# A fused linear-attention and FFN layer: order of the last tiles, filler work on TensorE, and the place of four weight transposes

### Which function is being tuned?

```python
def reference(x, W_attn, b_attn, W_proj, b_proj, weight, bias):   # x: 8 x 1024 x 512, f32
    h = layernorm(x)
    q, k, v = split(h @ W_attn + b_attn)             # 16 heads of 32
    q, k = elu(q) + 1, elu(k) + 1
    # causal linear attention along the 1024 tokens of a batch
    kv, ksum = running sums of k v^T and of k
    y = (q kv) / (q ksum + 1e-6)
    x = x + y @ W_proj + b_proj
    h = layernorm(x)
    # FFN: h and weight clipped to +-448, rounded to fp8 (e4m3), product as f16
    return x + (fp8(h) @ fp8(weight).T) + bias
```

### What was edited?

On TensorE, eight transposes of the identity (into a part of the score bank that nobody reads any more) stand between the transposes of tile 62 and of tile 63. On ScalarE, the copy of an FFN result out of its bank, which stood at the end of steps 60 to 62, stands in the following step behind the copy of y's transpose. On VectorE, the last tile's half of the normalisation comes ahead of the residual sum of tile 61. On the sync engine, two of the four transposes of the FFN weight are issued at the start of step 1 and two at the old place.

```diff
@@ tensor
+            def warm(times):
+                pe.wait_ge(s_ident, 2)
+                for _ in range(times):
+                    e.transpose(S[:, 0, 0:P], ident[:, :], ident[:, :])
...
                 if n == NT:
                     ffn(n - 3)
                     t2(n - 2)
+                    pe.wait_ge(s_y, NT)
+                    warm(8)
                     last_t2()
                     ffn(n - 2)
                     last_ffn()
@@ scalar
                     ahead(chunks(n)[0])
                     if tail(n - 1):
                         t_y(n - 1)
+                        ffn(n - 3)
                     if tail(n):
                         t2(n - 2)
...
-                if 2 <= n <= NT:
+                if 2 <= n <= NT and not (n < NT - 1 and tail(n)):
                     ffn(n - 2)
@@ vector
                 if n == NT:
+                    last_norm()
                     ffn(n - 3)
-                    last_norm()
                     last_t2()
@@ sync
+            def t_wf(f):
+                sp.wait_ge(s_wfd, 4 + f)
+                e.dma_start(wft[:, :, f * P:(f + 1) * P], w_b[:, f, :], transpose=True).then_inc(s_wft, 16)
...
+                if n == 1:
+                    t_wf(0)
+                    t_wf(1)
                 if n + 2 < NT:
                     t_k(n + 2)
                 if n % 4 < 3 and n + 8 < NT:
                     t1(n + 8)
                 if n == 1:
                     t_y(n)
-                    for f in range(4):
-                        sp.wait_ge(s_wfd, 4 + f)
-                        e.dma_start(wft[:, :, f * P:(f + 1) * P], w_b[:, f, :], transpose=True).then_inc(s_wft, 16)
+                    t_wf(2)
+                    t_wf(3)
```

### Where does the old version spend its time?

How to read it: one execution, slowest core, us unless ns; L and a number is a source line. 1 busy time by engine, 2 the same in 40 slices (tenths; PEclk the granted TensorE clock), 3 DMA queues, 4 the chain that set the end, 5 groups by cost and what they waited for, 6 DMA issues and landing times.

```text
span 951.8 us, 44822 instructions
## 1 busy us (share of the span) xinstructions
PE 924.0 (97%) x19524; PEld 490.8 (52%) x19524; DVE 733.6 (77%) x1404; ACT 746.2 (78%) x1358; POOL 642.0 (67%) x713
## 2 busy tenths in 40 slices
PE   5998999999999999999999999999999999999896
PEld 2454555555555555555555555555555555555454
DVE  6998879787787777778687677768778687776796
ACT  5787687877878788787878878788787968878773
POOL 5659777766767677676676677676676776754533
PEclk9999999999999999999999999999999999999999
DMA  7925464566564555566455556555446466453331
GB/s 266 144 49 116 92 119 102 97 119 97 97 119 106 96 110 112 89 112 114 89 110 118 85 109 114 105 94 124 89 100 124 96 97 119 85 91 70 64 75 51
DMA packets 252036, 99.12 MB, mean 104 GB/s; under 512 B 232384, under 2 KB 232640, under 8 KB 251840
## 3 DMA queue, kind: packets, MB, share of 16 engines
q1 hardware_dynamic: 251840, 96.25, 52.7%
HBM read 22.81 MB, written 16.78 MB: 42 GB/s over the span
## 4 chain that ended last, share of the span: by engine, by line
PE 89%; DVE 3%; POOL 3%; issue 2%; ACT 2%; SPq 1%; DMA 1%; POOLq 0%; ACTq 0%; DVEq 0%
PE R L235 76%; PE S L235 13%; DVE raw L730 1%; SPq L1269 1%; POOL st L1020 1%; POOL xn L1022 1%; ACT raw L469 0%; POOL xs L1067 0%; DVE v L719 0%; PE R L239 0%; DVE st L691 0%; POOL raw L1053 0%; DMA x2t<-x2b 0%; ACT ktok L469 0%; DMA xs<-in_L_attn_x 0%
## 5 line engine op out<-in xcount | busy, mean ns | idle before, releaser
L235 PE MATMUL R<-xt,wh 128*128 128x512 f16 x1024 | 306.3, 381 | 2.4 <-ACT wh L469 2.4
L707 DVE SCALAR_TENSOR_TENSOR qk<-qk,rel 128x512 f32<-128x512 f32 x128 | 113.0, 885 | 117.6 <-ACT rel L481 117.5
L469 ACT ACTIVATE raw<-qk 64x512 f32<-64x512 f32 x256 | 160.8, 628 | 50.4 <-PE S L235 47.2
L235 PE MATMUL R<-xt,wl 128*128 128x512 f16 x512 | 193.6, 379 | 0.0
L1074 POOL TENSOR_TENSOR yhl<-y,yhl 128x512 f16<-128x512 f32 x60 | 70.1, 1168 | 147.9 <-ACT yhl L469 147.8
L235 PE MATMUL R<-wh,xt 128*128 128x512 f16 x512 | 158.0, 379 | 0.0
L235 PEld LDWEIGHTS R<-xt,wh 128*128 128x128 f16 x1024 | 96.7, 98 | 116.3 <-DVE xt L873 2.6
L730 DVE TENSOR_TENSOR raw<-S,causal 64x1024 f32<-64x1024 f32 x128 | 155.8, 1217 | 0.9
L1020 POOL TENSOR_TENSOR st<-st,half 128x1 f32<-128x1 f32 x127 | 93.3, 735 | 91.3 <-DVE st L696 90.5
L235 PE MATMUL R<-wph,yt 128*128 128x512 f16 (+1 forms) x520 | 133.2, 379 | 4.1 <-ACT yt L469 2.2
L478 ACT ACTIVATE qk<-R,bqk,wm 128x512 f32<-128x512 f32 x128 | 98.9, 773 | 34.4 <-PE R L235 33.7
(11 more groups left out here) (106 smaller groups left out, 1414.5 us busy)
## 6 DMA issues: line engine op xcount, KB each, us to landing
xs<-in_L_attn_x SPq DMA_DIRECT2D x64, 256.0 KB, 3.2
out<-xs SPq DMA_DIRECT2D x63, 256.0 KB, 2.6
raw<-in_L_attn_W_attn SPq DMA_DIRECT2D x3, 1024.0 KB, 10.3
xs<-in_L_attn_W_proj SPq DMA_DIRECT2D x4, 256.0 KB
raw<-in_L_ffn_weight SPq DMA_DIRECT2D x1, 1024.0 KB, 17.3
raw<-raw SPq DMA_TRANSPOSE x63, 3.5
x2t<-x2b SPq DMA_TRANSPOSE x62, 2.5
xt<-xnhl SPq DMA_TRANSPOSE x60, 3.2
```

Of the source, the lines that this page charges most:

```text
L235: return e.matmul(out, a, b, start=start, stop=stop, skip_group_check=True)
L469: return e.activation(out, in_, ACT.Copy, **more)
L707: e.scalar_tensor_tensor(qk[j % 2][:, i, :], qk[j % 2][:, i, :], 1.0, rel[:, (u - 1) % 2, :], ALU.min, ALU.add).then_inc(s_phi, 1)
```

### What were the times without the change?

| what | value |
|---|---|
| median of 3 runs | 953.29 us (951.97 to 955.04) |
| profiled execution, its own time | 953.48 us |
| its span | 951.8 us |
| TensorE matmul busy | 924.0 us, 97% |
| VectorE / ScalarE / GpSimd busy | 77% / 78% / 67% |
| TensorE busy from 75 to 80, 85 to 90, 90 to 95 us | 3.90, 4.26, 3.18 of 5 us |
| TensorE busy from 940 to 945 us | 2.64 of 5 us, granted clock 0.93 |
| GpSimd's power for the tile before the last (same shape as the last tile's) | 0.55 us |

### What was expected?

TensorE was taken to bound the kernel, busy for 97% of the span. Gains of 2.5 (start), 0.45 (GpSimd's power) and 1.2 (clock), less 0.7 (tail), made 3.4 us: 949.9 us, range 948.2 to 952.2.

### What happened to the run time?

The kernel needs nearly the same time, 0.42% less.

The changed kernel takes 950.20 us (median of 7, 948.85 to 951.65); the kernel before takes 953.52 us (median of 7, 951.97 to 955.99). The ratio is 0.9958, 95% interval 0.9943 to 0.9973: 4.0 us faster by the ratio, 3.3 by the medians.

A forecast was written before the change was run, and what follows sets the result against it.

The forecast's parts named there:

- the largest term: Start: two of four FFN weight transposes issued earlier, so TensorE stops waiting for tile 0's x2 transpose; about 2.5 us gained.
- the size of the loss: Tail: VectorE's residual sum waits for ScalarE's moved FFN copy; 0.5 to 0.9 us lost after slack, 0.7 in the sum.
- lands before TensorE asks for it: Start: tile 0's x2 transpose, issued 2.5 to 3 us earlier, arrives before TensorE needs it, removing a 2.56 us wait.
- None given back: After the start: the gain of about 2.5 us stays whole, since the engines behind have slack.
- y's copy came no earlier: Tail, next step: no gain for y's copy, as the earlier tile's FFN copy leaves 2.02 us idle for ScalarE's busy stretch.
- The power on GpSimd: End: run without the residual sum beside it, it takes about 0.55 us instead of 1.00; gain 0.45 us.
- The clock: End: eight transposes fill TensorE's gap and hold the clock; last matmuls need about half, VectorE then limits; 1.2 us, 70%.

### Why was the prediction right, and where a step of it missed?

The forecast was 949.9 us, as a sum of 2.5 us from the start, 0.45 and 1.2 from the end, less 0.7 in the last steps. The measured median is 950.20 us, down from 953.52. The direction and the total held; the reason given for the largest term and the size of the loss were off. That the total came so near is in part luck: in the traces the terms are 1.6 to 1.8, 0.45 and 1.4, less 0.4, and the errors of the start and of the loss cancel in part.

**Main cause: the earlier issue of two weight transposes.** Before, the four transposes of the FFN weight stood in a row for 6.09 us in the one DMA queue, the transpose of x2 (the second layernorm's output, the FFN's input) of tile 0 was issued behind them, and TensorE idled 2.56 us for it. Two of the four now go out at 72.72 us, while the queue waited anyway. With this part alone the kernel took 952.33 us beside 954.52, ratio 0.9975 (0.9960 to 0.9990), or 2.4 us (1.0 to 3.8). In its trace 1.8 us are won from y of tile 1 to y of tile 3 (28.83 to 27.07), y being VectorE's last step of a tile's attention. The timed gain may be larger than that, though the interval includes 1.8, because the old wait also endangers the clock: in two of the four traces that have it, TensorE ran on at the low clock behind a wait of 2.66 and 2.48 us (granted clock 0.61 and 0.69 over 4 us) and the stretch took 30.11 and 29.74 us. Behind 2.56 and 2.75 us the clock held. The means of four traces each are 29.38 with the old order and 27.10 with the new: 2.3 us. The mean granted clock of the timed executions points the same way, 0.9970 with this part alone and 0.9955 before. An estimate: a stretch of 4 us at 0.57 lowers the mean of a span of 952 us by 0.0018, so the difference is that of 0.8 such stretches in an execution.

**The step that missed: "lands before TensorE asks for it", sized 2.5 us.** The transpose was issued 2.85 us earlier, as forecast, but it took 4.71 us to land and not 2.96, and TensorE still waited 1.25 us. I had carried over a landing time measured at another moment of the queue. Why it took longer stays open: with the 256 KB load of x moved behind the transpose it landed in 3.9 us, but the kernel before had that load just as close ahead. The wait was not the last bound either: the forecast counted on slack in the engines behind TensorE, and in this stretch they had none. In that run TensorE did not wait, yet the stretch from y of tile 1 to y of tile 3 still took 27.07 us. Against the changed kernel without fillers, which waited 1.09 us, TensorE's lead of 0.76 us was down to 0.09 us at the next projection, which waited for the transpose of what GpSimd makes, and VectorE worked almost without a gap from y of tile 2 to y of tile 3 (12.70 us). So the term was put at 2.5 us for a reason that yields only 1.6 to 1.8 us. That it comes out near 2.5 in the mean is luck as far as the prediction goes: it did not count the clock here.

**"None given back" held.** From y of tile 3 to y of tile 58 the kernel before took 777.89 us, the changed one 777.75 and the kernel with the early transposes alone 777.82. Over all eight traces it was 777.75 to 779.60, with a mean of 778.10 in the four with the new order and 778.68 in the others. In this stretch TensorE sets the pace, so a lead won in step 2 is kept for nearly 800 us.

**The last steps cost 0.2 to 0.4 us, not 0.7.** The forecast was that the residual sum would wait for ScalarE's moved copy and cost 0.5 to 0.9 us after slack. The mechanism was as argued: the FFN copy moved behind y's copy on ScalarE, VectorE's residual sum did not move in its own order, and it idled 1.74 us for the copy. y of tile 62 came 1.52 us later against tile 61, but y of tile 63 got 1.14 of it back, since the next step was bound by ScalarE's row of copies and not by VectorE; of the 0.38 us that are left, 0.15 come back by ScalarE's last `yt` copy, the one of y's transpose (2.05 us behind y of tile 63 before, 1.90 after). That y's copy came no earlier also held: from one `yt` copy to the next it took 8.25 us before (923.09 to 931.34) and 8.25 after (920.05 to 928.30). The intended gain of this part does not exist; in the three traces that have it, y of tile 61 to y of tile 63 takes 18.43 or 18.44 us, and in the five that don't 18.05 to 18.30.

**The power on GpSimd: 0.45 us, as forecast.** GpSimd's power in the last tile's normalisation took 1.00 us beside VectorE's residual sum (0.99 to 1.00 in the three traces with that order), and 0.55 us with VectorE's half of the normalisation ahead of the sum (0.54 to 0.56 in five). The Trainium skill, "Advanced Engine Details and Errata", section "VectorE Performance Modes", says that VectorE's second port to the on-chip memory is shared with GpSimd, and that GpSimd instructions and VectorE instructions in a two-port mode block each other. These two times agree with that, though no run here shows the port or the mode itself.

**The clock: 0.9 to 1.4 us where it would otherwise have fallen; 1.2 was forecast.** In the profiled pair, the time from ScalarE's last `yt` copy to the end of the span went from 14.87 to 12.98 us, and the power explains 0.45 of it. The rest, 1.4 us, is TensorE at 2.4 GHz in its last transposes and matmuls (0.63 and 2.16 us) instead of 1.2 GHz for most of them (0.84 and 3.41). That is not the half that was forecast for the matmuls, since a part of the 3.41 us ran at the full clock already. The fillers, the eight transposes of the identity in the gap before the last transposes, are the likeliest reason. With them alone the clock held and the end took 13.53 us; with VectorE's normalisation moved ahead of the residual sum and nothing else it fell and the end took 13.91 us, 0.95 more than with the same order and the clock held (12.96). Four traces of four with fillers held the clock, and one of four without did. But the one exception matters: the changed kernel without fillers also held it, and took 951.29 us with a ratio of 0.9963, which the intervals cannot tell from 0.9958. The mean granted clocks do not settle it: 0.9961 with the normalisation moved alone and 0.9972 with fillers alone, but 0.9980 in the changed kernel without fillers and 0.9989 with them, and 0.9978 with them and the load moved. How often the fillers save this time, and so their mean worth, stays open between about nothing and 1.4 us.

The Trainium skill, "TensorE: Matmul & The Clock Gate", section "Part 4: PE-mode transpose", says that transposes do not count as busy for the clock in the same way as matmuls. By that rule, eight filler transposes would do nothing for the clock. The four traces of four speak against it here, beside one of four without them, without proving the contrary.

**What the profiled pair exaggerates.** The spans differ by 4.7 us. Of this, 1.92 us lie between y of tile 58 and y of tile 60, where the clock of the kernel before fell to 1.2 GHz after a hole of 2.13 us in TensorE's work, and that of the changed kernel did not after a hole of 1.86. Three other traces lost the clock behind a hole of 1.86 us and one behind 2.41, and two more kept it behind 1.86 and 1.87. With the normalisation moved alone or the fillers alone, which change nothing there, the stretch took 22.55 and 22.53 us, as in the changed kernel (22.52); in the four other variants it took 23.81 to 25.78. Nothing that was changed in the kernels sorts these eight traces, so it is put down to differences between executions.

The parts add up within their noise: 2.4 us (1.0 to 3.8) for the start alone and 1.2 (-0.3 to 2.8) for fillers with the normalisation first, by their ratios, less 0.4, are 3.2 us beside a measured 3.3 by the medians and 4.0 (2.6 to 5.4) by the ratio.

### What carries over to other kernels?

When a queue issues in order, look for bulk transfers that stand between two urgent ones, and move those whose data is ready into a stretch where the queue waits anyway; in this kernel, bound by TensorE for 97% of its span, the early gain lasted to the end. Take the landing time of a moved transfer from its new neighbours in the queue and not from its old place, and ask what bounds the step once it has landed: once TensorE no longer waited here, nothing more was won, since the other engines' work came next. And count a long wait on TensorE twice: for itself, and for the clock that it may lose for some microseconds behind it. Here gaps of 1.86 to 2.75 us lost it in some traces and kept it in others. When a copy is moved back in one engine's order, move its consumer in the other engine's order as well, or the consumer waits in front of urgent work. Moving the consumer as well was not run here.

### What did the runs show that was not expected?

- How much of an execution runs at the low clock differs between executions of one program. The kernel before ran 31 times on one chip with a mean granted clock between 0.992 and 1.000, and took 956.3 to 958.1 us at 0.992 and 950.4 us at 1.000. In the pair of profiles above, most of the 1.92 us between y of tile 58 and y of tile 60 come from one such stretch.
- Waits of 2.5 to 2.75 us on TensorE near 90 us lost the clock in two of four traces, for 0.9 and 1.3 us of time (29.74 and 30.11 us from y of tile 1 to y of tile 3, where 28.83 and 28.84 were taken with the clock held). The longest wait kept it.
- A gap of 1.9 us on TensorE before its last transposes lost the clock in one trace (945 to 949 us at 0.57) and kept it in another. The Trainium skill, "TensorE: Matmul & The Clock Gate", section "Part 1: The HAM clock gate", says of a kernel's start that the number of slow matmuls varies between runs of the same kernel. The spread seen here, late in the span, is of the same kind.
- TensorE stands still in the middle of the `S<-v,raw` matmuls of step 59 in all eight traces, behind the 103rd of 128: 1.86 or 1.87 us in six, 2.13 and 2.41 us in two, with no wait that the profile names. In each of them a transfer of 16 KB on the queue that the profile calls "instruction" starts within 0.5 us of the hole's start, which points at the loading of code. No run tests it, and the cause stays open.
